# Two graph layers over 8 units a core: whole products behind W·a, a loaded by GpSimd, and a new written order on every engine

## The chip, the cores and the metric

The kernel runs on all 8 cores of one Trainium2 chip, each with its own share of the batch. The metric is the device time of the slowest core in microseconds (us).

## What is computed

The input x is 64 samples of 128 nodes and 256 features; adj is one 128x128 mask. Each core has 8 samples, called units here. Cut to what matters:

```python
def gat(x, W, a, beta, mask):            # first layer
    h = x @ W
    s1, s2 = h @ a[:256, 0], h @ a[256:, 0]
    e = leaky_relu(s1[:, :, None] + s2[:, None, :], 0.2) * mask
    return elu(softmax(e, 2) @ h + beta * h)

def transformer(x, w_qkv, w_proj, b_proj, gamma, bt, mask):   # second, 8 heads of 32
    q, k, v = heads(x @ w_qkv)
    p = softmax(where(mask == 0, -inf, q @ k.T * 32 ** -0.5))
    o = (p @ v) @ w_proj + b_proj
    return o + layernorm(o) * gamma + bt

h = relu(layernorm(x)); x = x + gat(h, W, a, beta, adj)
h = relu(layernorm(x)); x = x + transformer(h, ..., adj)
```

All of it is float32.

## The kernel before

One function, gat_transformer, writes every engine's instructions by hand. Units go in pairs (groups 0 to 3) that share tiles. Each engine has a block with small helpers (z_turn, gat_product, maxima, p_exp and so on), and below them a list of calls with unit numbers: that list is the engine's order. Nothing is scheduled by a planner at run time. An engine does its list strictly in turn and waits on counting semaphores; the dictionaries at the head of the file (P_EXPS, MAXIMA, SCORES and so on, made by turns()) say at which count a unit's result is there, and which engine does a piece that several can do (P_T_ACT and P_T_DVE for the copy of the turned p, for instance). The *_BANK lists give the PSUM bank of each product.

First layer, for each unit: DVE takes statistics and moments of x (layer_stats, layer_moments, L933 and L939), DVE or GpSimd centres it (centred, L945 or L1295), PE transposes it (z_turn, L354), ACT copies it with relu (h_copy, L724), PE multiplies by W and, in two more columns, by W·a (gat_columns, L360), ACT copies that (hw_copy, L737). PE turns s2 (s2_turn, L379), ACT adds s1 with leaky relu (leaky, L741), DVE masks and takes the maximum (e0_masked, negate_max_0), ACT exponentiates (p0_exp, L747), DVE inverts the sum (inverse_0), ACT or GpSimd scales (p0_scale), PE turns p0 (p0_turn, L386), DVE adds beta times the identity (p0_t_copy, L983), PE multiplies by h·W (att0, L390). ACT's h_exp (L757) and DVE's elu_low and elu_high (L989, L995) make x1.

Ahead of it PE turns W (w_turn, L331) and a (a_turn, L322) and multiplies them (w_times_a, L339); ACT's copies between are w_t_copy, a_copy and wa_copy. Units 0 and 1 use gat_product_without_sums for the 256 columns of W, and gat_sums for the two of W·a once wa_ready is there. keep_warm (L490) issues matmuls whose results nobody reads.

Second layer: statistics of x1, norm (DVE or GpSimd), z_turn, ACT's h_high (a rounded part in float32r, L730) and DVE's h_low (the remainder, L958). w_qkv is split likewise, by ACT (wq_high, L701) and by DVE or GpSimd (wq_low, L914 or L1265). Q, K and V of a pair are three products each (three_products, L313). Scores of a unit are 16 small matmuls in four banks (scores, L440); DVE adds the mask and takes minima (maxima, L1018), half a unit at a time; ACT exponentiates (p_exp, L779) into p, of which there are NP = 3 buffers; PE turns p (p_turn, L448), ACT or DVE copies it to p_t, also NP buffers (p_t_copy, L787 or L1026). PE multiplies with v (av, L465), the inverted sums are spread (inv_spread, L1034 or L1312), turned (inv_turn, L476) and copied; DVE multiplies (normalise, L1046), PE projects (proj, L481 and L484), DVE and GpSimd do the last layer norm and the sum, and SP or ACT stores. mask() (L905) makes the mask that maxima add; it is called once on DVE, just ahead of maxima(0, 1).

ACT's queue issues W, a, adj, beta, the last pair of x and w_qkv; SP's the rest. The release of buffers is by number: p_exp of unit u waits for the turn of p of unit u - NP, p_t_copy for av of unit u - NP, maxima of unit u for the exponentials of unit u - 2.

The start of PE's list before, as an example of the order:

```python
            z_turn(0, 1)
            w_times_a()
            gat_product_without_sums(0)
            pe.wait_ge(wa_ready, 1)
            keep_warm(6, 1)
            gat_product_without_sums(1)
            pe.wait_ge(wa_ready, 1)
            gat_sums(0)
            gat_sums(1)
```

## Time and profile before

| | us |
|---|---|
| median of 3 runs | 82.3 (81.9 to 82.59) |
| the profiled execution's own time | 82.32 |
| its span, slowest core (core 6) | 80.5 |
| spans of the other cores | 79.5 to 80.2 |
| busy PE / DVE / ACT / GpSimd | 73.1 / 64.6 / 58.0 / 42.7 |

The span is from the first to the last instruction of a core; the device time has 1.8 us around it. The granted clock of PE is 0.98 to 1.00 on every core. A busy PE is not PE at its peak, since the ends of matmuls are modelled. Idle time of an engine that others don't wait for costs nothing.

### The profile page before, as it was taken

The numbers are of one execution on the slowest core, as the hardware profiler recorded it, in microseconds if no ns is written. First come the engines' busy times: TensorE is split into PE (matmuls) and PEld (weight loads), VectorE is DVE, ScalarE is ACT, GpSimd is POOL, SyncE is SP. The second block draws the span as 40 slices with busy tenths as digits, with TensorE's granted clock in tenths as the row PEclk, the third lists the DMA queues.
The fourth block names the chain that finished last, engine by engine and source line by source line (L and its number), as shares of the span: only waits on it lengthen the run. The fifth ranks groups of instructions, "written<-read, shape, count | busy, mean of one in ns | idle before, by whom it ended". The sixth has DMA issues, their size and how long they took to land.

```text
span 80.5 us, 2113 instructions; the slowest of 8 cores (79.5 to 80.5 us)
## 1 busy us (share of the span) xinstructions
PE 73.1 (91%) x656; PEld 58.7 (73%) x656; DVE 64.6 (80%) x300; ACT 58.0 (72%) x220; POOL 42.7 (53%) x89
## 2 busy tenths in 40 slices
...
DMA packets 3525, 3.87 MB, mean 48 GB/s; under 512 B 310, under 2 KB 3258, under 8 KB 3514
## 3 DMA queue, kind: packets, MB, share of 16 engines
...
q10 hardware_dynamic: 1110, 1.51, 6.1%
...
HBM read 2.69 MB, written 1.05 MB: 46 GB/s over the span
## 4 chain that ended last, share of the span: by engine, by line
PE 67%; DVE 24%; issue 4%; POOLq 1%; ACT 0%; POOL 0%; DVEq 0%
PE bank L313 15%; PE bank L448 8%; PE bank L360 8%; PE bank L490 7%; DVE masked L1018 6%; PE score L440 5%; PE bank L484 4%; PE bank L354 4%; PE bank L390 3%; PE bank L465 3%; DVE stats L933 2%; DVE x L989 2%; DVE x L995 2%; PE bank L476 1%; DVE z L1058 1%
## 5 line engine op out<-in xcount | busy, mean ns | idle before, releaser
L779 ACT ACTIVATE p<-masked,neg_max 128x128 f32<-128x128 f32 x64 | 25.0, 411 | 0.0
L1018 DVE CUSTOM_DVE_ANT_0 masked<-score,mask_add 128x128 f32<-128x128 f32 x64 | 14.2, 287 | 0.9 <-PE score L440 0.8
L779 ACT ACTIVATION_READ_ACCUMULATOR p<-masked,neg_max 128x1 f32 x64 | 13.5, 211 | 0.0
L1277 POOL TENSOR_TENSOR var_eps<-moments,eps 128x1 f32<-128x1 f32 (+1 forms) x18 | 3.7, 205 | 15.3 <-DVE moments L939 15.3
L1290 POOL TENSOR_TENSOR rstd<-var_eps,minus_half 128x1 f32<-128x1 f32 (+1 forms) x18 | 11.2, 622 | 1.2
L313 PE MATMUL bank<-h_hi,wq_lo 128*128 128x256 f32 x32 | 9.6, 299 | 0.5 <-DVE h_lo L958 0.5
L448 PE MATMUL bank<-ident,p 128*128 128x128 f32 x64 | 9.4, 280 | 0.0
L313 PE MATMUL bank<-h_hi,wq_hi 128*128 128x256 f32 x32 | 9.0, 281 | 0.0
L313 PE MATMUL bank<-h_lo,wq_hi 128*128 128x256 f32 x32 | 9.0, 280 | 0.0
L490 PE MATMUL bank<-warm 128*128 128x512 bf16 x16 | 7.0, 539 | 1.4 <-DVE warm L1068 1.2
L448 PEld LDWEIGHTS bank<-ident,p 128*128 128x128 f32 x64 | 6.9, 140 | 1.5 <-issue 0.6
L787 ACT ACTIVATE p_t<-bank 128x512 f32<-128x512 f32 x11 | 6.4, 601 | 2.0 <-PE bank L448 2.0
L360 PE MATMUL bank<-wx,h 128*128 128x258 f32 (+2 forms) x36 | 7.8, 352 | 0.0
L484 PE MATMUL bank<-wp,inv_t 128*128 128x256 f32 x28 | 7.2, 379 | 0.0
L313 PEld LDWEIGHTS bank<-h_hi,wq_lo 128*128 128x128 f32 x32 | 6.0, 188 | 1.5 <-DVE h_lo L958 1.1
L360 PEld LDWEIGHTS bank<-wx,h 128*128 128x128 f32 x36 | 6.2, 190 | 0.8
L933 DVE BATCH_NORM_STATS2 stats<-xs 128x6 f32<-128x256 f32 x8 | 3.2, 420 | 3.9 <-DMA xs<-in_x_dram 3.9
L1312 POOL COPY inv_rep<-inv_sum 128x256 f32<-128x256 f32 x3 | 1.2, 396 | 9.3 <-DVE inv_sum L1030 9.3
L313 PEld LDWEIGHTS bank<-h_lo,wq_hi 128*128 128x128 f32 x32 | 6.0, 189 | 0.0
L313 PEld LDWEIGHTS bank<-h_hi,wq_hi 128*128 128x128 f32 x32 | 6.0, 189 | 0.0
L440 PE MATMUL score<-k,q 32*128 32x128 f32 x128 | 5.8, 296 | 0.0
L354 PE MATMUL bank<-ident,z 128*128 128x128 f32 x30 | 5.7, 284 | 0.2 <-DVE z L951 0.2
...
## 6 DMA issues: line engine op xcount, KB each, us to landing
...
```

What stands on the lines that cost most here:

```text
L313: mm = pe.matmul(dst, lhs(i, c), rhs(j, c), start=(n == 0), stop=(n == 3 * C - 1))
L354: mm = pe.transpose(bk[Z_BANK[k][u]][:, c * N:(c + 1) * N], z[u][:, c * P:(c + 1) * P], ident[:, :])
L360: mm = pe.matmul(bk[HW_BANK[u]][:, first:last], h[g][:, c, b * N:(b + 1) * N], wx[:, c, first:last], start=(c == 0), stop=(c == C - 1))
L440: mm = pe.matmul(bk[j][:, c * N:(c + 1) * N], q[g][rows, c, tok], k[g][rows, c, tok], start=True, stop=True)
L448: mm = pe.transpose(dst[:, i, :], p[u % NP][:, s * HC + i, :], ident[:, :])
L484: mm = pe.matmul(dst, o_t[u][:, c * N:(c + 1) * N], wp[:, c, :], start=False, stop=(c == C - 1))
L490: pe.matmul(bk[bank][:, :], warm[:, 0:P], warm[:, :], start=True, stop=True)
L779: ins = act.activation(p[u % NP][:, at, :], masked[u % 2][:, at, :], ACT.Exp, scale=-1.0, bias=neg_max[u][:, s, j, c:c + 1], accum_out=sum ...
L787: act.activation(p_t[u % NP][:, s * HC:(s + 1) * HC, :], heads(bk[PT_BANK[u, s]])[:, :, :], ACT.Copy).then_inc(p_t_act, 1)
L933: dve.bn_stats(stats[k][g][:, b, :], src).then_inc(stats_ready[k], 1)
L1018: ins = dve.tensor_tensor_reduce(masked[u % 2][:, s * HC + j * C + c, :], src[:, j, c, :], mask_add[:, :], 1.0, HIGHEST, ALU.add, ALU.min, ...
L1290: pool.tensor_tensor(rstd[k][g][:, cols], var_eps[k][g][:, cols], minus_half[:, cols], ALU.pow).then_inc(rstd_ready[k], 1)
```

## The change

Units 0 and 1 no longer have their products in two parts: both are gat_product, behind wa_ready. a is loaded through GpSimd's queue as its first instruction. NP goes from 3 to 4. All lists of calls, the tables of turns, the split of shared work between engines, and the PSUM banks are new. mask() is now called on DVE between the statistics of units 3 and 2 of the first layer. The helpers and every instruction's shape are as before. The diff, cut:

```diff
-P0_POOL = turns(1, 5, 7)
+P0_POOL = turns(0, 2, 5, 6, 7)
-P0_ACT = turns(0, 2, 3, 4, 6)
+P0_ACT = turns(1, 3, 4)
-WQ_LOW_POOL = turns(0, 2)
+WQ_LOW_POOL = turns(0, 1)
-WQ_LOW_DVE = turns(1)
+WQ_LOW_DVE = turns(2)
-V_ACT = turns(0, 2)
+V_ACT = turns(0, 1, 3)
-V_DVE = turns(1, 3)
+V_DVE = turns(2)
-K_ACT = turns(1, 2, 3)
+K_ACT = turns(0, 2)
-K_DVE = turns(0)
+K_DVE = turns(1, 3)
-P_T_ACT = turns((0, 1), (3, 1), (2, 1), (4, 0), (5, 0), (5, 1), (4, 1), (6, 1), (6, 0), (7, 0), (7, 1))
+P_T_ACT = turns((0, 1), (0, 0), (1, 0), (1, 1), (2, 1), (3, 1), (4, 0), (4, 1), (5, 1), (2, 0), (6, 0), (7, 1))
-P_T_DVE = turns((0, 0), (1, 0), (1, 1), (2, 0), (3, 0))
+P_T_DVE = turns((3, 0), (5, 0), (6, 1), (7, 0))
-INV_T_ACT = turns(4, 5, 6, 7)
+INV_T_ACT = turns(3, 4, 2, 6, 7)
-INV_T_DVE = turns(0, 3, 2, 1)
+INV_T_DVE = turns(0, 1, 5)
-AVS = turns(0, 1, 2, 3, 4, 5, 6, 7)
+AVS = turns(0, 1, 3, 4, 5, 2, 6, 7)
-SCORES = turns(0, 1, 2, 3, 5, 4, 6, 7)
+SCORES = turns(0, 1, 2, 3, 4, 5, 7, 6)
-P_EXPS = turns((0, 1), (0, 0), (1, 0), (1, 1), (2, 0), (3, 1), (3, 0), (2, 1), (5, 0), (4, 0), (4, 1), (5, 1), (6, 1), (6, 0), (7, 1), (7, 0))
+P_EXPS = turns((0, 1), (0, 0), (1, 0), (1, 1), (2, 1), (2, 0), (3, 0), (3, 1), (4, 0), (4, 1), (5, 0), (5, 1), (7, 0), (6, 1), (6, 0), (7, 1))
-NP = 3
+NP = 4
...
@@ -492,197 +492,190 @@
  pe.wait_ge(warm_ready, 1)
  keep_warm(7, 8)
  w_turn()
+ keep_warm(6, 2)
+ a_turn()
  pe.wait_ge(pool_const, 1)
  keep_warm(5, 1)
  z_turn(0, 0)
- keep_warm(6, 1)
- a_turn()
- keep_warm(4, 2)
+ w_times_a()
+ pe.wait_ge(h_ready, HS[0])
  z_turn(0, 1)
- w_times_a()
- gat_product_without_sums(0)
+ spread_beta()
+ pe.wait_ge(wa_ready, 1)
  pe.wait_ge(wa_ready, 1)
  keep_warm(6, 1)
- gat_product_without_sums(1)
- pe.wait_ge(wa_ready, 1)
- gat_sums(0)
- gat_sums(1)
+ gat_product(0)
+ gat_product(1)
+ s2_turn(0)
+ z_turn(0, 2)
  z_turn(0, 3)
- z_turn(0, 2)
- s2_turn(0)
- spread_beta()
  s2_turn(1)
  pe.wait_ge(h_ready, HS[3])
- keep_warm(4, 1)
+ keep_warm(4, 2)
  gat_product(3)
- pe.wait_ge(leaky_ready, LEAKYS[1])
  gat_product(2)
+ p0_turn(0)
+ s2_turn(3)
+ z_turn(0, 4)
+ p0_turn(1)
  z_turn(0, 5)
- s2_turn(3)
- p0_turn(0)
- z_turn(0, 4)
- pe.wait_ge(p0_t_ready, P0_T_COPIES[0])
- keep_warm(5, 1)
  att0(0)
+ pe.wait_ge(leaky_ready, LEAKYS[3])
+ att0(1)
+ gat_product(5)
  s2_turn(2)
- p0_turn(1)
  gat_product(4)
- pe.wait_ge(leaky_ready, LEAKYS[2])
- att0(1)
+ pe.wait_ge(exp_ready, H_EXPS[0])
+ pe.wait_ge(x1_ready, X1S[0])
  z_turn(0, 6)
- s2_turn(4)
- pe.wait_ge(x1_ready, X1S[0])
- gat_product(5)
- z_turn(0, 7)
  s2_turn(5)
  pe.wait_ge(x1_ready, X1S[1])
- keep_warm(6, 1)
+ z_turn(0, 7)
+ s2_turn(4)
+ pe.wait_ge(h_ready, HS[6])
+ keep_warm(5, 1)
+ gat_product(6)
+ pe.wait_ge(leaky_ready, LEAKYS[5])
+ gat_product(7)
+ z_turn(1, 0)
+ s2_turn(6)
  p0_turn(2)
  p0_turn(3)
- pe.wait_ge(leaky_ready, LEAKYS[5])
- z_turn(1, 0)
+ z_turn(1, 1)
  att0(2)
- gat_product(7)
- pe.wait_ge(h_lo_ready, H_LOWS[0])
- gat_product(6)
- z_turn(1, 1)
- s2_turn(7)
- pe.wait_ge(x1_ready, X1S[2])
- p0_turn(4)
+ pe.wait_ge(leaky_ready, LEAKYS[6])
  att0(3)
- p0_turn(5)
- att0(4)
  wait_wq(0)
  wait_h1(0)
  q_product(0)
+ wait_wq(1)
+ k_product(0)
+ s2_turn(7)
+ wait_wq(2)
+ pe.wait_ge(q_act, Q_ACT[0])
+ v_product(0)
  pe.wait_ge(leaky_ready, LEAKYS[7])
- att0(5)
- s2_turn(6)
- wait_wq(1)
- pe.wait_ge(exp_ready, H_EXPS[4])
- pe.wait_ge(x1_ready, X1S[4])
- k_product(0)
- wait_wq(2)
- pe.wait_ge(leaky_ready, LEAKYS[6])
- v_product(0)
+ p0_turn(4)
  wait_qk(0)
  scores(0)
- p0_turn(7)
+ p0_turn(5)
  z_turn(1, 3)
+ att0(4)
  pe.wait_ge(v_act, V_ACT[0])
+ z_turn(1, 2)
+ att0(5)
+ pe.wait_ge(h_hi_ready, H_HIGHS[3])
+ pe.wait_ge(h_lo_ready, H_LOWS[3])
  p0_turn(6)
- z_turn(1, 2)
- att0(7)
- att0(6)
  wait_h1(1)
  k_product(1)
- pe.wait_ge(exp_ready, H_EXPS[7])
- pe.wait_ge(x1_ready, X1S[7])
+ pe.wait_ge(p0_t_ready, P0_T_COPIES[6])
  q_product(1)
- pe.wait_ge(k_act, K_ACT[1])
- z_turn(1, 5)
- pe.wait_ge(x1_ready, X1S[6])
- z_turn(1, 4)
- v_product(1)
  pe.wait_ge(max_ready, MAXIMA[0, 0])
  scores(1)
- wait_h1(2)
- q_product(2)
- pe.wait_ge(v_dve, V_DVE[1])
+ pe.wait_ge(k_dve, K_DVE[1])
  p_turn(0, 1)
+ pe.wait_ge(x1_ready, X1S[5])
  p_turn(0, 0)
- z_turn(1, 7)
+ pe.wait_ge(q_act, Q_ACT[1])
+ att0(6)
...
@@ -690,7 +683,6 @@
         @block.scalar
         def _(act):
  act.dma_start(wx[:, :, 0:D], gat_w.rearrange("(c p) f -> p c f", p=P)).then_inc(w_loaded, 16)
- act.dma_start(a_sb[:, :], gat_a.rearrange("(i d) a -> i (d a)", i=2)).then_inc(a_loaded, 16)
  act.dma_start(adj_sb[:, :], adj).then_inc(adj_loaded, 16)
  act.dma_start(beta_row[:, :], gat_beta.rearrange("(a n) -> a n", a=1)).then_inc(beta_loaded, 16)
  act.dma_start(xs[3][:, :, :], x[3 * PAIR:4 * PAIR, :, :].rearrange("b n d -> n b d")).then_inc(x_loaded[4], 16)
@@ -800,102 +792,102 @@
  w_t_copy()
  a_copy()
  h_copy(0)
+ wa_copy()
  h_copy(1)
- wa_copy()
  hw_copy(0)
  hw_copy(1)
+ leaky(0)
  h_copy(3)
- leaky(0)
+ leaky(1)
  h_copy(2)
- leaky(1)
  p0_exp(0)
+ p0_exp(1)
  hw_copy(3)
- p0_scale(0)
- p0_exp(1)
+ p0_scale(1)
+ hw_copy(2)
  leaky(3)
- hw_copy(2)
  h_copy(4)
  h_copy(5)
  h_exp(0)
+ h_exp(1)
+ wq_high(0)
+ wq_high(1)
+ hw_copy(5)
  leaky(2)
- wq_high(1)
  hw_copy(4)
+ h_copy(6)
+ h_copy(7)
+ leaky(5)
+ p0_exp(3)
  p0_exp(2)
- h_exp(1)
- p0_exp(3)
  leaky(4)
- hw_copy(5)
- p0_scale(2)
+ hw_copy(6)
  p0_scale(3)
- leaky(5)
- wq_high(0)
- h_copy(7)
+ hw_copy(7)
  h_high(0)
- h_copy(6)
+ leaky(6)
+ h_high(1)
+ wq_high(2)
+ h_exp(2)
+ h_exp(3)
+ bias_high()
+ p0_exp(5)
  p0_exp(4)
- h_exp(2)
- p0_exp(5)
- hw_copy(7)
+ q_copy(0)
  p0_scale(4)
- hw_copy(6)
- h_high(1)
- h_exp(3)
+ k_copy(0)
  leaky(7)
- h_exp(4)
- wq_high(2)
- bias_high()
- q_copy(0)
- h_exp(5)
- leaky(6)
+ v_copy(0)
  p0_exp(6)
  p0_exp(7)
- p0_scale(6)
- v_copy(0)
  h_high(3)
  h_high(2)
- h_exp(7)
+ h_exp(4)
+ p_exp(0, 1)
+ h_exp(5)
+ p_exp(0, 0)
+ q_copy(1)
+ p_t_copy(0, 1)
+ p_exp(1, 0)
...
@@ -1073,179 +1065,181 @@
  centred(0)
  layer_stats(0, 1)
  layer_moments(0, 1)
- centred(1)
+ layer_stats(0, 3)
+ mask()
+ beta_identity()
  layer_stats(0, 2)
- layer_stats(0, 3)
  layer_moments(0, 2, 3)
  centred(3)
  centred(2)
  layer_stats(0, 4)
  layer_stats(0, 5)
- layer_moments(0, 4, 5)
- centred(4)
+ layer_stats(0, 6)
  dve.wait_ge(adj_loaded, 16)
  e0_masked(0)
- beta_identity()
+ layer_moments(0, 4, 5)
  negate_max_0(0)
+ e0_masked(1)
+ centred(5)
+ negate_max_0(1)
+ inverse_0(0)
+ centred(4)
  layer_stats(0, 7)
- e0_masked(1)
- inverse_0(0)
- negate_max_0(1)
- layer_stats(0, 6)
+ inverse_0(1)
  layer_moments(0, 6, 7)
  dve.wait_ge(beta_ready, 1)
  p0_t_copy(0)
- inverse_0(1)
+ centred(7)
+ p0_t_copy(1)
+ centred(6)
  e0_masked(3)
- centred(6)
- p0_t_copy(1)
  elu_low(0)
+ elu_low(1)
+ elu_high(0)
+ elu_high(1)
+ layer_stats(1, 0)
+ layer_moments(1, 0)
  e0_masked(2)
- elu_high(0)
+ layer_stats(1, 1)
  negate_max_0(2, 3)
- layer_stats(1, 0)
- wq_low(1)
- layer_moments(1, 0)
- elu_low(1)
+ layer_moments(1, 1)
+ norm(0)
  inverse_0(2, 3)
- e0_masked(4)
- elu_high(1)
- layer_stats(1, 1)
- norm(0)
- layer_moments(1, 1)
+ norm(1)
+ e0_masked(5)
  p0_t_copy(2)
  p0_t_copy(3)
- e0_masked(5)
+ h_low(0)
+ h_low(1)
+ e0_masked(6)
+ wq_low(2)
+ elu_low(2)
+ e0_masked(4)
  negate_max_0(4, 5)
- h_low(0)
- elu_low(2)
+ elu_high(2)
+ elu_low(3)
+ layer_stats(1, 2)
+ elu_high(3)
  inverse_0(4, 5)
- elu_high(2)
- layer_stats(1, 2)
- p0_t_copy(4)
- h_low(1)
- p0_t_copy(5)
- elu_low(3)
- e0_masked(7)
- elu_low(4)
- elu_high(3)
- elu_high(4)
  layer_stats(1, 3)
  layer_moments(1, 2, 3)
- layer_stats(1, 4)
- elu_low(5)
- e0_masked(6)
+ e0_masked(7)
+ norm(3)
  negate_max_0(6, 7)
- elu_high(5)
- k_copy(0)
+ p0_t_copy(4)
+ dve.wait_ge(mask_ready, 1)
+ maxima(0, 1)
  inverse_0(6, 7)
- layer_stats(1, 5)
- norm(3)
- bias_low()
- layer_moments(1, 4, 5)
- p0_t_copy(7)
- p0_t_copy(6)
+ p0_t_copy(5)
  h_low(3)
  h_low(2)
- elu_low(7)
+ elu_low(4)
+ elu_high(4)
+ p0_t_copy(6)
+ layer_stats(1, 4)
+ maxima(0, 0)
+ k_copy(1)
+ elu_low(5)
+ bias_low()
+ elu_high(5)
+ maxima(1, 0)
+ inverse(0)
+ layer_stats(1, 5)
+ inv_spread(0)
+ p0_t_copy(7)
+ layer_moments(1, 4, 5)
+ maxima(1, 1)
...
@@ -1330,61 +1324,54 @@
  add_eps(0, 0)
  inverse_std(0, 0)
  add_eps(0, 1)
+ centred(1)
  inverse_std(0, 1)
  add_eps(0, 2, 3)
  inverse_std(0, 2, 3)
- centred(5)
  add_eps(0, 4, 5)
+ p0_scale(0)
  inverse_std(0, 4, 5)
- centred(7)
- p0_scale(1)
  add_eps(0, 6, 7)
  inverse_std(0, 6, 7)
+ wq_low(0)
  add_eps(1, 0)
  negate_mean(0)
  inverse_std(1, 0)
+ negate_mean(1)
  add_eps(1, 1)
- negate_mean(1)
  inverse_std(1, 1)
- norm(1)
+ p0_scale(2)
+ wq_low(1)
+ ln_beta_less_one()
+ x1_beta(0)
  p0_scale(5)
- wq_low(0)
- wq_low(2)
  add_eps(1, 2, 3)
+ negate_mean(2, 3)
  inverse_std(1, 2, 3)
- negate_mean(2, 3)
  norm(2)
+ x1_beta(1)
...
```

In the rest of the second layer, units run 0, 1, 3, 4, 5, 2, 6, 7 behind the scores, where before they ran 0 to 7 in turn; unit 2's second half is turned after unit 5's. K's copy for the last pair moves to DVE and V's to ACT. SP stores unit 2 after unit 5.

## Rows read from the trace of the kernel before

**Rows 1.** The page: busy time, share of the span, instructions.

```profile
PE 73.1 (91%) x656; PEld 58.7 (73%) x656; DVE 64.6 (80%) x300; ACT 58.0 (72%) x220; POOL 42.7 (53%) x89
```

**Rows 2.** Windows: us, then busy us of PE, PEld, DVE, ACT, POOL; granted clock.

```profile
20.00:32.60 12.60, 12.43 (x91) 10.23 (x91) 11.30 (x43) 10.36 (x33) 7.97 (x17) 1.00 0.01 2
32.60:76.30 43.70, 42.46 (x477) 35.65 (x476) 39.76 (x203) 36.29 (x155) 23.78 (x43) 1.00 0.06 20
```

**Rows 3.** Chain of waits in order of time: start us, us, what.

```profile
5.62 0.43 PE bank L490
...
7.90 0.79 PE bank L339 x8
...
9.88 1.65 PE bank L360 x12
...
12.90 1.74 PE bank L360 x8
...
34.62 1.06 DVE mask_add L905
```

**Rows 4.** Timeline of the start: start us, us, what [idle before].

```profile
1.23 0.58 ACTq L693 DMA_DIRECT2D a_sb<-in_L_gnn_a_dram  x1
...
7.49 0.75 DVE L933 BATCH_NORM_STATS2 stats<-xs 128x6 f32<-128x256 f32 x2 [1.21 <-DMA xs<-in_x_dram]
...
11.12 0.92 ACT L737 ACTIVATE hw<-bank,rstd 128x258 f32<-128x258 f32 x2 [2.22 <-PE bank L360]
```

**Rows 5.** Groups by line: count, busy us, mean ns of one, idle before.

```profile
L701 ACT ACTIVATE wq_hi<-wq 128x512 fp32r<-128x512 f32 x3 | 1.9, 626 | 0.0
...
L1265 POOL TENSOR_TENSOR wq_lo<-wq,wq_hi 128x512 fp32r<-128x512 f32 x2 | 2.6, 1282 | 1.3 <-ACT wq_hi L701 1.3
...
L1295 POOL TENSOR_SCALAR z<-xs,moments 128x256 f32<-128x256 f32 x2 | 2.4, 1220 | 3.0 <-DVE moments L939 3.0
```

**Rows 6.** Timeline of the graph layer, all engines.

```profile
17.82 0.15 DVE L972 TENSOR_REDUCE neg_max<-max 128x2 f32<-128x2 f32 x1
...
18.40 0.36 ACT L757 ACTIVATE exp_h<-bank 128x256 f32<-128x256 f32 x1
...
25.08 0.39 PE L313 MATMUL bank<-h_hi,wq_lo 128*128 128x256 f32 x1
```

**Rows 7.** Timeline of PE: the second group's K product.

```profile
32.59 0.39 PE L313 MATMUL bank<-h_hi,wq_lo 128*128 128x256 f32 x1
```

**Rows 8.** Timeline of PE, block after block.

```profile
49.14 0.37 PE L313 MATMUL bank<-h_hi,wq_lo 128*128 128x256 f32 x1
...
52.16 0.73 PE L440 MATMUL score<-k,q 32*128 32x128 f32 x16
52.82 0.66 PE L448 MATMUL bank<-ident,p 128*128 128x128 f32 x4
...
53.45 0.37 PE L481 MATMUL bank<-bias_parts,pick 128*128 128x256 f32 x1
...
54.52 1.04 PE L448 MATMUL bank<-ident,p 128*128 128x128 f32 x8
...
55.92 0.64 PE L465 MATMUL score<-p_t,v 128*32 128x128 f32 x16
56.52 1.08 PE L448 MATMUL bank<-ident,p 128*128 128x128 f32 x8
```

**Rows 9.** Waits of PE from 32.6 to 76.3 us.

```profile
PE bank L481 <- DVE inv_t L1046: 0.5, 1, 0.5
PE bank L313 <- DVE h_lo L958: 0.5, 1, 0.5
```

**Rows 10.** One line of DVE: durations ns, smallest, median, largest.

```profile
L1034 DVE COPY inv_rep<-inv_sum x5: 294/294/743, 48.4 to 72.7; 128x256 f32<-128x256 f32 x5
```

**Rows 11.** Timeline of the end.

```profile
74.51 0.42 DVE L1046 TENSOR_TENSOR inv_t<-bank,inv_t 128x256 f32<-128x256 f32 x1
...
75.22 1.02 PE L484 MATMUL bank<-wp,inv_t 128*128 128x256 f32 x4
```

More of the change, by code:

```diff
@@ L298, in _ @@
             store(1)
-            store(2)
             store(3)
@@ L302, in _ @@
             store(5)
+            store(2)
             store(6)
@@ L595, in _ @@
             wait_qk(1)
[L596 removed]
+            pe.wait_ge(p_t_act, P_T_ACT[1, 0])
             scores(2)
[L598 to L607 removed]
@@ L639, in _ @@
+            pe.wait_ge(p_t_act, P_T_ACT[1, 1])
+            q_product(2)
+            pe.wait_ge(p_t_act, P_T_ACT[2, 1])
+            inv_turn(1)
+            scores(3)
+            pe.wait_ge(res_ready, RESIDUALS[0])
+            z_turn(1, 7)
+            pe.wait_ge(inv_t_dve, INV_T_DVE[1])
+            v_product(2)
+            pe.wait_ge(h_hi_ready, H_HIGHS[7])
+            pe.wait_ge(h_lo_ready, H_LOWS[7])
+            z_turn(1, 6)
             av(1)
-            pe.wait_ge(y_ready, CENTRES[0])
```

413 lines of the change are left out of this document (197 added, 216 removed).

## The prediction

> **What bounds the kernel now.** I read the page first [rows 1]: PE is busy 91% of the span, DVE 80%, ACT 72%, GpSimd 53%. One engine leads, and two others are close behind it. The windows place this [rows 2]: between 20 and 32.6 us PE is busy 12.43 of 12.60 us with DVE at 11.30, and between 32.6 and 76.3 us PE has 42.46 of 43.70 with DVE at 39.76 and ACT at 36.29. Through most of the span the order of PE's work is therefore what counts, and a reordering can win only what PE stands idle, or lose it by a new wait. The chain of waits [rows 3] shows that it passes through PE's products, warm-up matmuls included, and through one instruction of DVE that is long for its size, the mask. The waits of PE [rows 9] are short: 0.5 us each for the low half of h and for the last normalisation. At the start PE and ACT wait for one another: ACT is idle 2.22 us ahead of the first copy of h·W [rows 4], because the first two units' products stand in two parts and the two columns of sums come last [rows 3].
>
> I follow PE through three marks, and at each note what work it still owes in comparison with before: A, the first matmul of the first Q product, now 25.08 us [rows 6]; B, the first matmul of K for the second pair, now 32.59 us [rows 7]; C, the end of the last projection, 75.22 + 1.02 = 76.24 us [rows 11].
>
> **Start, to mark A.** Before, the transposes of W end at 5.62 and a warm-up matmul there takes 0.43 us [rows 3]. After the change two of these follow, then the transposes of a (0.25 us, taken as two of the transposes in [rows 8], below), one more warm-up, and those of z(0): 7.4 us. W times a takes 0.79 [rows 3]: 8.15. Then come z(1) and beta, about 0.25 each, and one warm-up at the faster pace, 0.2: the whole products begin at 8.9. Two of them take 1.74 as in the chain [rows 3] and end at 10.65. Before, the split ones end at 9.88 + 1.65 = 11.53 [rows 3]. The lead is 0.9 us, and the first copy of h·W runs at 9.9 where it was 11.12 [rows 4].
>
> The load of a itself moves from ACT's queue, which it occupied for 0.58 us [rows 4], to GpSimd's. Everything behind it on ACT's queue, the adjacency, beta, the last pair of x and w_qkv, starts 0.5 us earlier; none of these is what PE waits for, so I take nothing, between nothing and 0.3 us of gain. GpSimd's constants stand behind the issue; the identity matrix has to be there only at the transposes of W, over 2 us later. The cost is between nothing (a lands before 6.5 us) and a rival below. The Trainium skill, page "DMA: Bandwidth & Descriptors", section "Anatomy of one DMA", gives about 2.0 us fixed for a transfer issued by GpSimd; an estimate by that page is a landing near 3 us, so no wait, and no run here shows such a transfer yet.
>
> Half of the lead is spent at once. DVE now runs the mask between the statistics of units 3 and 2: 1.06 us on the chain [rows 3]. The statistics of 3 can't start before x lands, 7.49 us [rows 4]. From there: 0.4 for them (two take 0.75 [rows 4]), 1.06 mask, 0.4 statistics of 2, and 1.2 for beta's identity, two moments and two centrings, an estimate at 0.2 to 0.35 each by DVE's pace: z(2) is ready at 10.6, just as PE asks for it. With its transposes, the copy of h(3) behind two other steps of ACT and two warm-ups, product 3 starts at 12.45 where it was 12.90 [rows 3]: the lead is 0.45 us. Unit 1's centring by GpSimd takes 1.22 [rows 5] and is ready at 7.4, ahead of its turn.
>
> Next ACT takes both exponentials of the first two units together: the second runs near 16.5 instead of 18.40 [rows 6]. But two high halves of w_qkv (0.63 each [rows 5]) then stand ahead of the scores of units 2 and 3, so their maxima come at 19.5 instead of 17.82 [rows 6]. GpSimd spends 1.28 us on a low half [rows 5] ahead of the variance of unit 0, and unit 1's normalisation on DVE stands behind a reciprocal that needs both late exponentials: 21.75. From there transposes, high half on ACT, low half on DVE, 0.4 to 0.9 each with its queue: mark A at 24.1, 1.0 us earlier. Three transposes and one attention product (0.8 us) that were done before A are now owed.
>
> **Mark A to B.** Q and K take 1.5 us each, by 24 matmuls in 3.02 us [rows 8]: 27.1. V waits a little for Q's copy and ends at 28.75, the scores (0.66, 52.16 to 52.82 [rows 8]) at 29.6. Then attention of unit 5 waits some 0.6 us, because DVE now takes the first half of the second softmax's maxima ahead of it. I get B at 32.15, 0.44 us earlier. Owed there: two attention products and a transpose that were done, 1.05 us. Lead and debt leave PE 0.6 us behind.
>
> **Mark B to C.** The block list is the same but for the order: 9 products of 1.51, 7 scores of 0.66, 8 projections of 1.07 (53.45 to 54.52), 8 products with v of 0.60, 16 transposes of p at 0.44 and 8 of the inverse at 0.26 (two of each in 1.40, 54.52 to 55.92 [rows 8]), 4 transposes of z of 0.25: 13.6 + 4.6 + 8.6 + 4.8 + 7.0 + 2.1 + 1.0 = 41.7 us. Before, 32.59 + 41.7 = 74.3, and C is 76.24, so 1.95 us are waits. After, ACT's first exponential of the second layer starts near 31.7, where DVE's mask alone ended at 35.68 [rows 3]. ACT and DVE then run ahead of PE, which removes waits as that of [rows 9] for h; the last normalisation's wait of 0.6 stays, and the walk through the new order meets some 0.65 more, around the attention of unit 7 and the later low halves. Sum: 32.15 + 41.7 + 1.05 + 1.25 = 76.15, 0.09 earlier.
>
> The rest has no price of its own. Four buffers instead of three for p and its turned copy: no wait in the rows is for such a buffer, so they give nothing unless the new order needs them; between 0 and 0.3 us. Copies that change engine (one more turned p on ACT, one fewer K, one more V): their sum stays within 0.3 us on either engine, beside PE. The end behind C, statistics to store, has the same instructions: 0.
>
> In terms: lead at B -0.44, debt +1.05, waits -0.70, total -0.09 us. The profiled execution took 82.32 us (span 80.5 and 1.8 around it), the same as the median of 82.3: forecast 82.2 us. What this measurement tells from no change is about 1%, 0.8 us: 81.5 to 83.1.
>
> **Rivals.** *PE's short gaps shrink: faster.* The blocks' 41.7 holds hand-overs between them: one pair of transposes of p and of the inverse takes 0.63 us (52.82 to 53.45) and the next ones 0.70 [rows 8], so 0.035 a block, and over some 60 blocks 2.1 us. If ACT and DVE are 3 us ahead, half of that and half a microsecond of the waits that I left in go: 82.2 - 1.6 = 80.6 at the far end, 81.2 as its own value. For it: ACT starts the big softmax 4 us earlier. Against: the hand-overs stand in the rows even where PE waits for nobody.
>
> *DVE becomes the bound from 29 to 46 us: slower.* In that stretch DVE has, without a gap in my walk, the last four units' additions and statistics, and from 30 us the maxima too; PE's waits (attention 5 and 7, low halves of units 4 and 5) all end on it. It decides once DVE's sequence runs more than 3% longer than I took it. The row for the contention: the same copy takes 294 ns and once 743 ns, beside GpSimd [rows 10]; three such are 1.35 us. Time 82.2 + 1.4 = 83.6. Against: before, DVE is at 90 and 91% over both long stretches [rows 2] without holding PE up for more than 0.5 us at once [rows 9]. The Trainium skill, page "SBUF — State Buffer", section "SBUF: two separate sides", calls the ports shared by VectorE and GpSimd an exclusive lock held for a whole instruction. By that rule each of the long GpSimd steps (1.28 us) could hold DVE up once, 2 us in sum and some 84.2; the trace agrees for the one copy.
>
> *a comes late: slower.* PE's transposes of a now stand ahead of everything; if a lands at 8 us, 1.5 us after its turn, the lead of 0.9 turns into 0.6 lost: 82.2 + 1.2 = 83.4. For it: 2 KB in small pieces; against: five microseconds are given to it.
>
> *The whole products bring nothing.* If z(2) and z(3) come later than 11.2 us, the lead ends there, A is 24.6 and the time 82.7, inside the forecast's own range.
>
> **How the numbers follow.** Forecast and the last rival, within 1%: 0.38. Faster by over 1%: 0.37. Slower: 0.25, of it 0.19 by DVE and 0.06 by a. Two orders of this length walked are good to 1 us either way. The range reaches to the faster rival's far end, 80.6, and beyond DVE's 83.6 to 83.8; the forecast's own range is 81.5 to 83.1.
>
> **What would show it.** First copy of h·W at 9.9 us; product 3 at 12.45; the first Q product at 24.1; K of the second pair at 32.15 with two attention products behind it; the first maxima of the second softmax at 30; the last projection ending at 76.15; waits of PE on DVE for attention 5. I am wrong if A is off by more than 0.5 us, if PE waits over 2 us between B and C, or if the transposes of a wait for a DMA.

## The result, and the profile after

The changed kernel takes 82.12 us (median of 4) beside 82.43 us for the kernel before on the same chip. The ratio is 0.987, 95% interval 0.982 to 0.992: about 1.0 us faster. Executions of one kernel come in a fast and a slow state, and all ratios in this document are of fast ones (here 81.36 and 81.45 us of the changed kernel), while the medians take in both. The forecast was 82.2 us, within a range of 80.6 to 83.8 us.

The profiled execution of the changed kernel took 84.56 us, since DVE on its core 4 stood 4.42 us for x (82.8 us there, 78.8 to 79.8 us on the seven others). So the rows of after below are those of core 5, unless another core is named, and they are read against core 5 of before. There A is 24.44, B 31.91 and C 75.59, 0.65 us under the marks of core 6, which the rows and the forecast above are taken from. What lies between two marks is the same on every core to 0.1 us, but for a few cores that the table below names, and on that most of what follows rests.

The timeline of the start of core 5 after (start us, us, what, [idle before]):

```profile
1.24 0.79 POOL L1242 DMA_DIRECT2D a_sb<-in_L_gnn_a_dram  x1 [0.81 <-POOLq L1412]
...
6.41 0.21 PEld L322 LDWEIGHTS bank<-ident,a_sb 2*128 2x128 f32 x2 [0.84 <-DMA a_sb<-in_L_gnn_a_dram]
...
7.15 0.32 DVE L897 TENSOR_SCALAR mask_add<-adj_sb 128x128 f32<-128x128 f32 x1
...
8.78 1.91 PE L360 MATMUL bank<-wx,h 128*128 128x258 f32 x8
9.85 0.48 ACT L729 ACTIVATE hw<-bank,rstd 128x258 f32<-128x258 f32 x1 [1.12 <-PE bank L360]
10.72 0.48 ACT L729 ACTIVATE hw<-bank,rstd 128x258 f32<-128x258 f32 x1 [0.39 <-PE bank L360]
...
12.23 1.91 PE L360 MATMUL bank<-wx,h 128*128 128x258 f32 x8
```

And the end of the split products and product 3 on core 5 of before:

```profile
9.06 1.81 PE L360 MATMUL bank<-wx,h 128*128 128x256 f32 x12
...
12.09 1.91 PE L360 MATMUL bank<-wx,h 128*128 128x258 f32 x8
```

The first copy of h·W runs at 9.85 (core 5 of before: 10.47), but the products of the first two units end at 10.69 where they ended at 10.87, and product 3 starts at 12.23 where it started at 12.09: of the lead nothing is left by then. The mask takes 0.32 us here and 0.21 on seven of the eight cores, where its row had 1.06 [rows 3]. The loading of PE's weights stands 0.84 us for a, while PE still runs the two warm-up matmuls ahead of it.

The timeline of core 5 from mark A on:

```profile
22.60 1.36 POOL L1301 TENSOR_TENSOR xs<-x,lnb_m 128x512 f32<-128x512 f32 x1 [0.15 <-POOL lnb_m L1265]
...
22.74 1.77 DVE L906 TENSOR_TENSOR wq_lo<-wq,wq_hi 128x512 fp32r<-128x512 f32 x1
22.76 0.36 PE L313 MATMUL bank<-h_hi,wq_lo 128*128 128x256 f32 x1
...
25.09 0.15 DVE L964 TENSOR_REDUCE neg_max<-max 128x2 f32<-128x2 f32 x1
...
26.07 0.57 ACT L753 ACTIVATE q<-bank 128x512 f32<-128x512 f32 x1
...
26.79 0.36 PE L313 MATMUL bank<-wq_hi,h_lo 128*128 128x256 f32 x1 [0.82 <-ACT q L753]
...
29.40 0.29 DVE L1010 CUSTOM_DVE_ANT_0 masked<-score,mask_add 128x128 f32<-128x128 f32 x1 [0.29 <-PE score L440]
...
30.93 0.40 ACT L771 ACTIVATE p<-masked,neg_max 128x128 f32<-128x128 f32 x1
...
31.31 0.39 PE L313 MATMUL bank<-h_hi,wq_lo 128*128 128x256 f32 x1
```

Mark A is at 22.76, B at 31.31, and the big softmax starts at 30.93 (core 5 of before: 36.05). PE's long wait in this stretch is at V, which wants Q's copy (a short one of 0.3 us at attention 5 follows). Read it backwards: Q's copy stands behind the exponentials of units 4 and 5 on ACT, these wait for DVE's maximum (25.09), and DVE came to it late because its low half of w_qkv took 1.77 us beside a GpSimd step of 1.36.

Windows (columns as in [rows 2]), first B to C on core 5 of before, then two of core 5 after:

```profile
31.91:75.59 43.68, 42.49 (x477) 35.72 (x476) 39.75 (x202) 36.31 (x155) 23.73 (x43) 1.00 0.06 20
```

```profile
20.00:31.30 11.30, 10.12 (x79) 8.28 (x77) 9.43 (x41) 8.57 (x29) 7.58 (x13) 1.00 0.00 1
31.30:74.90 43.60, 42.92 (x483) 36.33 (x481) 39.51 (x204) 37.20 (x157) 20.94 (x41) 1.00 0.06 20
```

PE's waits of core 5 after from 21 to 76 us (in total, times, longest), and the end:

```profile
PE bank L313 <- ACT q L753: 0.8, 1, 0.8
PE bank L481 <- DVE inv_t L1038: 0.5, 1, 0.5
PE bank L390 <- DVE p_t L975: 0.3, 1, 0.3
```

```profile
73.85 1.03 PE L484 MATMUL bank<-wp,inv_t 128*128 128x256 f32 x4
```

From B to C, PE is busy 42.92 of 43.60 us, 98% where it was 97%; before B it is less full than it was, 10.12 of 11.30 (12.43 of 12.60 in [rows 2]). The wait for the low half of h [rows 9] is gone, the one for the last normalisation stays at 0.5, and C is at 74.88: 0.71 us earlier on the same core, which the interval of the ratio (0.4 us either way) allows.

### The profile page after: what moved, and what is told of

It reads as the page before. It is cut to its first block, busy times and chain, and to the rows that moved or that the text cites. A ratio compares the mean times of both kernels' runs of the same rounds, so it can differ in the third digit from the quotient of the medians.

```text
span 82.8 us, 2086 instructions; the slowest of 8 cores (78.8 to 82.8 us)
## 1 busy us (share of the span) xinstructions
PE 73.3 (89%) x646; PEld 58.7 (71%) x647; DVE 62.6 (76%) x301; ACT 58.1 (70%) x220; POOL 41.1 (50%) x89
## 3 DMA queue, kind: packets, MB, share of 16 engines
q10 hardware_dynamic: 1106, 1.51, 5.7%
HBM read 2.69 MB, written 1.05 MB: 45 GB/s over the span
## 4 chain that ended last, share of the span: by engine, by line
PE 55%; DMA 11%; DVE 9%; ACT 8%; POOL 7%; issue 5%; SPq 1%; POOLq 1%; DVEq 0%
PE bank L313 18%; DMA xs<-in_x_dram 11%; PE score L440 6%; PE bank L448 6%; PE bank L484 5%; PE bank L360 4%; PE bank L465 4%; PE bank L390 3%; PE bank L354 2%; POOL exp_h L1317 2%; ACT p L739 2%; DVE wq_lo L906 2%; PE bank L476 2%; POOL exp_h L1322 2%; PE score L448 2%
## 5 line engine op out<-in xcount | busy, mean ns | idle before, releaser
L771 ACT ACTIVATION_READ_ACCUMULATOR p<-masked,neg_max 128x1 f32 x64 | 12.3, 192 | 0.0
L1301 POOL TENSOR_TENSOR xs<-x,lnb_m 128x512 f32<-128x512 f32 x4 | 5.2, 1300 | 8.1 <-DVE x L987 7.9
L360 PE MATMUL bank<-wx,h 128*128 128x258 f32 x28 | 8.3, 446 | 0.2 <-ACT h L716 0.2
L313 PE MATMUL bank<-h_hi,wq_lo 128*128 128x256 f32 x28 | 8.4, 299 | 0.0
L313 PE MATMUL bank<-h_hi,wq_hi 128*128 128x256 f32 x28 | 7.9, 281 | 0.0
L313 PE MATMUL bank<-h_lo,wq_hi 128*128 128x256 f32 x28 | 7.8, 280 | 0.0
L448 PE MATMUL bank<-ident,p 128*128 128x128 f32 x48 | 7.3, 277 | 0.0
L448 PEld LDWEIGHTS bank<-ident,p 128*128 128x128 f32 x48 | 5.4, 141 | 1.0 <-issue 0.4
L729 ACT ACTIVATE hw<-bank,rstd 128x258 f32<-128x258 f32 x7 | 3.4, 482 | 3.5 <-PE bank L360 3.4
L484 PEld LDWEIGHTS bank<-wp,inv_t 128*128 128x128 f32 x32 | 5.5, 190 | 0.4
```

Source lines behind the costliest of these rows:

```text
L313: mm = pe.matmul(dst, lhs(i, c), rhs(j, c), start=(n == 0), stop=(n == 3 * C - 1))
L360: mm = pe.matmul(bk[HW_BANK[u]][:, first:last], h[g][:, c, b * N:(b + 1) * N], wx[:, c, first:last], start=(c == 0), stop=(c == C - 1))
L448: mm = pe.transpose(dst[:, i, :], p[u % NP][:, s * HC + i, :], ident[:, :])
L484: mm = pe.matmul(dst, o_t[u][:, c * N:(c + 1) * N], wp[:, c, :], start=False, stop=(c == C - 1))
L771: ins = act.activation(p[u % NP][:, at, :], masked[u % 2][:, at, :], ACT.Exp, scale=-1.0, bias=neg_max[u][:, s, j, c:c + 1], accum_out=sum ...
L1301: pool.tensor_tensor(xs[g][:, :, :], x1[g][:, :, :], lnb_m1[:, :].unsqueeze(1).broadcast_to([P, PAIR, D]), ALU.add).then_inc(x1b_ready, 1)
```

## The experiments

Twelve kernels ran, each timed in five rounds against the kernel before. The table gives each ratio and three distances read from the timelines, as medians over the eight cores: from the first Q product (A) to the first exponential of the big softmax, from there to the end of the last projection (C), and both together. They agree within 0.1 us on all eight cores, but for e2, e4 and e7, where one to three cores stand off by 0.2 to 1.1 us.

| kernel | ratio, 95% | A (us) | A to exp | exp to C | A to C |
|---|---|---|---|---|---|
| before | 1 | 24.46 | 11.62 | 39.53 | 51.16 |
| after | 0.9873 (0.9824 to 0.9922) | 22.90 | 8.17 | 43.98 | 52.15 |
| e1 before, mask at the start | 0.9933 (0.9908 to 0.9959) | 24.84 | 11.62 | 38.86 | 50.50 |
| e2 after, mask late | 0.9889 (0.9836 to 0.9942) | 23.78 | 7.27 | 43.96 | 51.23 |
| e3 before, whole products | 0.9975 (0.9941 to 1.001) | 24.51 | 11.63 | 39.51 | 51.16 |
| e4 after, a through ACT | 0.986 (0.9823 to 0.9898) | 22.63 | 8.18 | 43.98 | 52.17 |
| e5 before, additions later | 1.0 (0.9979 to 1.0021) | 24.31 | 11.63 | 39.69 | 51.31 |
| e6 before, four buffers | 0.9988 (0.997 to 1.0006) | 24.99 | 11.62 | 39.51 | 51.15 |
| e7 after, addition later | 0.9872 (0.9837 to 0.9906) | 22.56 | 7.11 | 45.02 | 52.14 |
| e8 after, maxima later | 0.9967 (0.9942 to 0.9992) | 22.77 | 9.35 | 43.59 | 52.93 |
| e9 after, addition in a free place | 0.9737 (0.9706 to 0.9768) | 22.64 | 7.11 | 43.98 | 51.08 |
| e10 after, both additions there | 0.9741 (0.97 to 0.9782) | 22.75 | 7.11 | 43.98 | 51.09 |
| e11 before, mask and whole | 0.991 (0.9853 to 0.9968) | 24.78 | 11.63 | 38.86 | 50.49 |
| e12 after, products split | 1.0005 (0.9987 to 1.0023) | 23.89 | 8.17 | 43.98 | 52.16 |

A itself moves by 0.3 us or so from core to core and run to run with the landing of x, so small differences of A alone say little. A to C holds the owed work too: it may be compared among kernels of one order, not across the two.

**The mask (e1, e2, e5).** In e1 the call mask() goes into the old order where the change has it; in e2 it goes back in the new one; in e5 it stays, and GpSimd's steps beside it move. The number of x1_beta is that of the pair.

```diff
e1, DVE (before)             e5, GpSimd (before)
      layer_stats(0, 2)      -    x1_beta(1)
+     mask()                 -    x1_beta(3)
...                          ...
      elu_high(6)                 norm(7)
-     mask()                 +    x1_beta(1)
                             +    x1_beta(3)
```

> The kernel before, with the mask made at the start of DVE's list, behind the statistics of unit 2, where GpSimd is idle, instead of just ahead of the first maxima. Theory (contention): the 1.13 us that the mask took at 34.5 us were 0.2 us of work and a wait for GpSimd's addition beside it; at the start it takes 0.2 to 0.3 us and the first maxima come 1.0 us earlier. If PE's second layer hangs on ACT's start, the time falls by 0.5 to 1.0 us (ratio 0.988 to 0.994). Rival (my prediction's sizes): the mask takes 1.1 us wherever it stands, the statistics behind it come 1.1 us later and the time stays or grows by up to 0.5 us (ratio 1.000 to 1.006).

> The kernel after, with the mask back just ahead of the first maxima of the second layer; nothing else. Theory: the front to the first Q product doesn't move by more than 0.3 us, the first maxima come 0.3 us later (no long GpSimd work beside it) up to 1.1 us (if it meets an addition of GpSimd), and PE's block list absorbs most of it: ratio to before 0.987 to 0.994. Rival (moving the mask is the whole gain): the time returns to that of before, ratio 0.998 to 1.003.

> The kernel before, with one edit on GpSimd alone: the two additions x1_beta of units 1 and 3 stand behind the centring of unit 7 instead of just ahead of it, so that no GpSimd step of 1.28 us runs beside DVE's mask. The mask keeps its old place. Theory (the mask is 0.2 us of work, and the rest of its 1.1 us was DVE held up by GpSimd): mask_add takes 0.2 to 0.35 us in its old place near 34.5, the first exponential of the big softmax starts 0.5 to 0.9 us earlier, first Q product to last projection 50.4 to 50.8 us instead of 51.16, ratio 0.990 to 0.997. Rival (the mask costs 1.1 us wherever it is next to the maxima, and only its place at the start made it cheap): mask 1.0 to 1.1, stretch 51.1 to 51.2, ratio 0.999 to 1.001.

The old place of the mask, first in the kernel before, core 5, then in e5:

```profile
33.61 2.53 POOL L1307 TENSOR_TENSOR xs<-x,lnb_m 128x512 f32<-128x512 f32 x2
33.86 1.13 DVE L905 TENSOR_SCALAR mask_add<-adj_sb 128x128 f32<-128x128 f32 x1
```

```profile
34.50 0.22 DVE L905 TENSOR_SCALAR mask_add<-adj_sb 128x128 f32<-128x128 f32 x1
...
41.99 1.30 POOL L1307 TENSOR_TENSOR xs<-x,lnb_m 128x512 f32<-128x512 f32 x1
43.22 0.41 POOL L1312 COPY inv_rep<-inv_sum 128x256 f32<-128x256 f32 x1
...
43.77 0.41 PE L476 MATMUL bank<-ident,inv_rep 128*128 128x128 f32 x2 [0.65 <-POOL inv_rep L1312]
```

With GpSimd's additions out of the way the mask takes 0.22 us in the same place; beside them 1.13. So 0.9 of its 1.1 us was DVE held up by GpSimd: the theory on its length holds. On the time e5 missed: the stretch came out 0.15 us longer, not 0.6 shorter. PE's wait for the low half of h [rows 9] is gone here too, but the additions, three in a row now, hold GpSimd's spread of the inverse sums, and PE waits 0.65 us for that. In e1, where the mask runs beside no GpSimd step (0.21 us) and the additions stay where they were, neither happens, and A to C shrinks by 0.66 us. It doesn't come through the first exponential, which stands 11.62 us behind A in all three; it comes behind it (39.53 to 38.86): PE's wait for the low half of h, which DVE makes behind the maxima [rows 9], is gone from e1's list.

Put back late in the changed kernel (e2), the mask costs nothing of its own, 0.25 us with no GpSimd addition beside it. There A comes 0.9 us later, and yet the first exponential where it was (31.21 and 31.07), so what holds A is not on the way to it. Ahead of A, on core 6:

```profile
20.78 1.51 DVE L943 TENSOR_SCALAR z<-x,neg_mean,rstd 128x256 f32<-128x256 f32 x1 [0.34 <-issue]
20.87 1.27 POOL L1259 TENSOR_TENSOR wq_lo<-wq,wq_hi 128x512 fp32r<-128x512 f32 x1
```

```profile
20.64 0.41 DVE L943 TENSOR_SCALAR z<-x,neg_mean,rstd 128x256 f32<-128x256 f32 x1
```

The last row is the same normalisation on that core of the changed kernel. There DVE started it 0.18 us ahead of GpSimd's scaling of unit 2 (20.82). In e2 that scaling was already running (20.54 to 20.91) when DVE's row begins, and GpSimd's next step followed at 20.87, so DVE came second. What makes DVE start later in e2 (its idle time there is put down to issue) was not followed; in time the two kernels can't be told apart (0.9889 and 0.9873). The mask at the start costs PE nothing: product 3 starts 1.50 us behind the second copy of h·W on seven cores of e2 and on six of the changed kernel, with the mask ahead of it or without.

**Whole or split (e3, e11, e12).** The change's first part alone in the old order, with the mask in the old order, and undone in the new one (there with bank 2 for the first product, since bank 6 holds W times a):

```diff
e3, e11 (before; e12 the other way round)
-    gat_product_without_sums(0)
     pe.wait_ge(wa_ready, 1)
     keep_warm(6, 1)
-    gat_product_without_sums(1)
-    pe.wait_ge(wa_ready, 1)
-    gat_sums(0)
-    gat_sums(1)
+    gat_product(0)
+    gat_product(1)
```

> The kernel before, with the first two units' products whole behind W a's columns; nothing else. Theory: PE issues 8 small matmuls fewer, the first copy of h W comes 0.9 us earlier, and of it 0.3 to 0.6 us reach the end, as later parts of the first layer wait for other things: ratio 0.993 to 0.997. Rival (the front lead is lost before the second layer): ratio 0.999 to 1.001. Rival (the whole 0.9 us arrives): 0.989.

> The kernel before with two parts of the change together: the mask at the start of DVE's list, and the first two graph products whole behind the W a columns. Theory (the mask is worth 0.66 us behind the first Q product, and the whole products nothing before it, as each did alone): first Q product to last projection 50.5 us, first Q product no earlier than in the kernel before (24.1 to 24.8), ratio 0.989 to 0.995. What is left to the changed kernel's ratio, 0.0 to 0.6%, then belongs to the new orders. Rival (the 0.5 us at the start survive once the mask no longer stands at the front of the second layer): ratio 0.984 to 0.988, as the changed kernel.

> The changed kernel with the first two graph products in two parts again, as in the kernel before: the columns of h W first, the two columns of sums of both behind them (and the first product in a bank of its own, since its old one holds W times a). It undoes the first part of the change alone, in the new order. Theory (the whole products release the first copy of h W half a microsecond earlier, and unlike in the old order the new one keeps it): first copy of h W 0.4 to 0.7 us later than the changed kernel's 9.2 to 10.2, first Q product 0.3 to 0.6 us later than 22.76, ratio 0.991 to 0.995. Rival (it is lost before the first Q product here too, as it was when the whole products were put into the kernel before): first Q product within 0.1 us of 22.8, ratio 0.986 to 0.989.

e3 on core 5, then e12 on core 3:

```profile
8.36 0.17 ACT L711 ACTIVATE wx<-bank 128x4 f32<-128x4 f32 x1 [0.41 <-PE bank L339]
...
8.59 0.39 PE L490 MATMUL bank<-warm 128*128 128x512 bf16 x1 [0.27 <-ACT wx L711]
...
8.82 1.91 PE L360 MATMUL bank<-wx,h 128*128 128x258 f32 x8
9.89 0.48 ACT L734 ACTIVATE hw<-bank,rstd 128x258 f32<-128x258 f32 x1 [1.35 <-PE bank L360]
10.77 0.48 ACT L734 ACTIVATE hw<-bank,rstd 128x258 f32<-128x258 f32 x1 [0.40 <-PE bank L360]
```

```profile
7.32 0.17 ACT L708 ACTIVATE wx<-bank 128x4 f32<-128x4 f32 x1 [0.40 <-PE bank L339]
...
7.80 1.13 PE L360 MATMUL score<-wx,h 128*128 128x256 f32 x4
...
8.99 1.02 PE L360 MATMUL bank<-wx,h 128*128 128x256 f32 x4
...
9.85 0.50 PE L360 MATMUL score<-wx,h 128*128 128x2 f32 x4
...
10.21 0.59 PE L360 MATMUL bank<-wx,h 128*128 128x2 f32 x4
10.39 0.48 ACT L731 ACTIVATE hw<-score,rstd 128x258 f32<-128x258 f32 x1 [2.40 <-PE score L360]
```

Split products need eight more matmuls for the sums: 7.80 to 10.80 is 3.0 us with the warm-up matmul between them, and whole ones with theirs take 2.14 (8.55 to 10.69 on core 5 of after). What the split buys is that PE starts on h·W before W·a is there. In the old order it needs that: the columns come at 8.1 on core 5 of before and at 8.4 in e3, PE has nothing else, and e3's whole products start 0.9 us after the split ones did (8.82 for 7.90 on core 5). The first copy comes 0.6 earlier, but the second ends only 0.14 earlier (11.25 for 11.39), and A doesn't move. The new order has put z(1) and beta into that gap; the columns are there in time, the split buys nothing and costs its 0.86 us. Undone, all of the change's gain is gone: A 1.0 us later, the ratio 1.0005. I had expected half of that. It is the price in this list: product 3 comes 1.0 us later and all behind it follows at the same distance; an order made for split products in the new kernel wasn't run. In the old order with the mask too (e11) the products again bring nothing: 50.49 us behind A as in e1.

**a through ACT's queue (e4).** One line of GpSimd's moves to ACT, behind W's load.

> The kernel after, with a loaded from ACT's queue behind W as before. Theory: a lands later than 5 us through GpSimd and PE waits 0.2 to 0.9 us for it; from ACT's queue it lands earlier, the first product starts 0.2 to 0.7 us earlier, but x and w_qkv land up to 0.5 us later; the time falls by 0.1 to 0.4 us (ratio to before 0.982 to 0.987). Rival (the load's queue is worth nothing or the move was a gain): the ratio is 0.988 to 0.994.

PE has no wait for a then, and the time is that of the changed kernel (0.986 and 0.9873, intervals nearly the same). The ratio lies in the range that I gave for a gain, but the first copy of h·W runs only 0.14 us earlier (9.69 and 9.83, medians of the cores), within what x's landing moves it: which queue loads a makes no difference that shows.

**Four buffers (e6).** NP = 4 in the kernel before.

> The kernel before with four buffers for p and its turned copy instead of three, all orders as before. Theory (the buffers are a condition of the new order, nothing waits for one in the old): first Q product to last projection 51.1 to 51.2 us on every core as before, ratio 0.999 to 1.001. Rival (the fourth buffer carries a part of the gain): the stretch is 0.3 us shorter or more, ratio 0.996 or less.

No median distance moved by more than 0.03 us. The buffers serve the new order: with three, the exponentials of unit 5's first half would wait for the turn of the half of unit 2 that PE's list has behind the turn of unit 5 that needs them, so neither could go on. That is read from the code; it wasn't run.

**What limits the second layer (e7, e8, e9, e10).** GpSimd's addition for the first pair moves, and the first maxima move.

```diff
e7, e9 GpSimd (after)                  e8, DVE (after)
     ln_beta_less_one()                -    dve.wait_ge(mask_ready, 1)
-    x1_beta(0)                        -    maxima(0, 1)
     p0_scale(5)                            inverse_0(6, 7)
...                                         p0_t_copy(5)
     norm(2)                                h_low(3)
+    x1_beta(0)   # e7                      h_low(2)
     x1_beta(1)                        +    dve.wait_ge(mask_ready, 1)
     p0_scale(6)                       +    maxima(0, 1)
     p0_scale(7)
+    x1_beta(0)   # e9
```

e10 is e9 with x1_beta(1) behind x1_beta(0) as well.

> The changed kernel with one edit on GpSimd: the addition x1_beta of unit 0 stands behind the normalisation of unit 2, just ahead of unit 1's addition, so that it doesn't run beside DVE's low half of unit 2's w_qkv. Theory (contention for the ports that DVE and GpSimd share is what holds the stretch from the first Q product to K of the second pair): wq_lo of DVE takes 0.7 us instead of 1.77 near 22.4, V no longer waits 0.8 us for the copy of Q, K of the second pair 0.4 to 0.8 us earlier after the first Q product, last projection 0.3 to 0.8 us earlier, ratio 0.978 to 0.984. Rival (normalisation and addition of GpSimd only change places and another step of DVE is hit instead, or the lead is spent before the end): stretch from the first Q product to the last projection within 0.15 us of 52.15, ratio 0.986 to 0.989.

> The changed kernel with DVE's first two maxima of the big softmax behind the low half of h of unit 2 instead of ahead of attention 5's steps. Theory of the prediction (attention 5 waits some 0.6 us because DVE takes the maxima first; the early start of ACT's exponentials is worth less than that): K of the second pair comes 0.3 to 0.6 us earlier, the first exponential starts 1.0 to 1.5 us later than 30.9, last projection 0.1 to 0.4 us earlier, ratio 0.982 to 0.986. Rival (ACT's head start is what removed the waits of the second stretch): K of the second pair no more than 0.3 us earlier and from there to the last projection 0.5 us or more longer than 43.57, ratio 0.988 to 0.994.

> The changed kernel with one edit on GpSimd: the addition x1_beta of unit 0 stands behind the scaling of unit 7's weights of the first softmax, where GpSimd has nothing to do for some 4 us, instead of in its old place (beside DVE's low half) or just ahead of unit 1's addition (where it held up the scaling of unit 6, 1.0 us of PE). Theory (the short waits of PE add up, and each that goes without another in its place is time won): from the first Q product to the last projection 51.2 to 51.6 us instead of 52.15, ratio 0.977 to 0.982. Rival (the next wait, on ACT's or DVE's list, takes the gain as it did in the run before): 52.0 to 52.3 us, ratio 0.986 to 0.989.

> As the run before it, with unit 2's addition (the second pair's) in the same free place too, so that neither of the two stands ahead of the scaling of units 6 and 7. Theory (GpSimd is late by its queue there): those weights are scaled as soon as their sums are there, first Q product to last projection another 0 to 0.3 us shorter. Rival (two additions of 2.5 us together in the free place run beside DVE's additions of the first layer, which take 0.76 instead of 0.41 us then, and delay GpSimd's own moments of units 4 and 5): 0.2 to 0.8 us longer than with the one addition moved.

e7, then e9, both on core 5:

```profile
21.88 0.69 DVE L906 TENSOR_TENSOR wq_lo<-wq,wq_hi 128x512 fp32r<-128x512 f32 x1
...
27.22 2.50 POOL L1301 TENSOR_TENSOR xs<-x,lnb_m 128x512 f32<-128x512 f32 x2
...
30.39 0.30 PE L386 MATMUL bank<-ident,p 128*128 128x128 f32 x1 [0.97 <-POOL p L1311]
```

```profile
22.52 0.69 DVE L906 TENSOR_TENSOR wq_lo<-wq,wq_hi 128x512 fp32r<-128x512 f32 x1
...
29.26 0.72 POOL L1311 TENSOR_SCALAR p<-p,inv_sum 128x128 f32<-128x128 f32 x2
...
29.94 1.56 POOL L1301 TENSOR_TENSOR xs<-x,lnb_m 128x512 f32<-128x512 f32 x1
...
72.67 1.02 PE L484 MATMUL bank<-wp,inv_t 128*128 128x256 f32 x4
```

e7's theory was right on the wait and wrong on the time. The low half takes 0.69 us, V waits no more, the big softmax starts 1.06 us sooner after A, and A to C is what it was: the addition now stands ahead of the scaling of unit 6's weights, and PE waits 0.97 us for that. In e9 it stands where GpSimd has nothing else to do. Both waits are gone, PE's list from 21 us on has only the last 0.5 and 0.3, and the 1.06 us reach the end: 0.9737, 2.6% under the kernel before and about 1.1 us under the changed one. It is the best version of this study. The second addition in that place (e10) changes nothing.

e8 tests a step of the prediction. With the first maxima behind attention 5's steps, PE's 0.3 us for them go from the list of waits, but B comes no earlier for it (8.53 us behind A, 8.55 in the changed kernel), and the big softmax starts 1.18 us later: 0.8 us are lost of A to C, and all but 0.3% of the change's gain. ACT's head start is worth more than PE's gaps there, the rival's case. It isn't so everywhere. In the changed kernel, e2, e4, e9, e10 and e12 the end lies 43.98 us behind the first exponential (column exp to C), but in all of these and in e7 it also lies 43.6 us behind B. In e7 the two part: the exponential comes 1.06 us sooner, B stays 8.54 us behind A, and the end stays with B. So an exponential that comes early buys nothing by itself, while one that is late costs (e8, 44.4 us from B to C), and what e9 gained is B: 7.49 us behind A. Which of ACT (busy 37.20 of 43.60), DVE (39.51) and PE (42.92) sets the stretch to the end no run here separates.

## Why the prediction was right, and where it missed

The range held the result, and all terms of the sum had their sign. But the likeliest case was no change that can be told (82.2 us, chance 0.38), and what came is the other case, faster by over 1% (0.37): the ratio times the 82.32 us that the sum began with is 81.3 us, 0.9 below the forecast and just outside its own range of 81.5 to 83.1.

- **The sum, B to C.** On core 5 the lead at B is 0.60 (forecast 0.44) and the lead at C 0.71 (forecast 0.09). The debt was right: the two attention products that are done behind B now take 0.44 and 0.63 us from their start to the next one's, with the turn that goes with them 1.1 (forecast 1.05); the rows are below. So the term for waits, -0.70 in the sum, was mis-sized: it came to -1.2. By the windows PE's idle time from B to C falls from 1.19 (the sum had 1.95) to 0.66 (1.25), that is by 0.53, while its busy time grows by only 0.42 us with 1.1 of work added. The other 0.67 us are thus shorter hand-overs in the rest of the list, for which the sum had nothing. The 0.65 us of new waits around attention 7 and the later low halves didn't come: the wait of 0.3 is ahead of B, and behind B PE's list has 0.5 alone.
- **The start.** On the clock the forecast looks right: the whole products from 8.9 to 10.65 ran 8.78 to 10.69, the first copy at 9.85 for 9.9, the transposes of a at 6.41 for 6.5. That is partly luck, since the forecast was made on core 6 and core 5 was 0.65 us earlier even before. The lead is what the sum counts: 0.9 was forecast at the end of the products and 0.45 at product 3, and core 5 had 0.18 and then -0.14. On core 6 product 3 came at 12.82 for a forecast of 12.45; before, it started there at 12.74 (the 12.90 of [rows 3] is a row of the chain).
- **The mask at 1.06 us.** I took elapsed time for a price. It is 0.2 us of work, and the rest of its row was DVE waiting beside GpSimd in that one place. But it isn't what spent the lead, as e2 shows.
- **Product 3 to A is the stretch that failed.** It takes 10.53 us where it took 12.34 (core 5), and the forecast had 11.65; all of the lead of 1.68 us at A (forecast 1.0) arises there. On core 6 the maxima of units 2 and 3 came at 19.23, near the forecast's 19.5, but unit 1's normalisation at 20.64 (the row under e2) and not at 21.75. The whole products don't make this stretch shorter, as e12 has 10.53 too, and with the mask late (e2) it is 11.4. Which of the moves in the new lists does make it shorter no run separates.
- **a's landing.** The Trainium skill, "DMA: Bandwidth & Descriptors", section "Anatomy of one DMA", led to an estimate near 3 us. The measurement decides: 5.1 us from issue to landing on core 5, at 6.3, and 3.8 to 5.3 us on the others. My bound for no cost was 6.5, and it held (e4); the rival needed a at 8 us.
- **Four buffers**, forecast at 0 to 0.3 us: 0.1%, inside the interval (e6).
- **Attention 5** was to wait 0.6 us behind the maxima: it waits 0.3, and the order that makes it wait is worth 0.8 us (e8). V's wait for Q's copy was foreseen, its 0.8 us and the cause not: DVE's low half beside GpSimd's addition. It takes most of what A had gained over the forecast, so that the lead at B is near the forecast's again. It was the one price of "DVE becomes the bound" that showed; nothing like that rival's 1.4 us did.
- **The rivals.** "The whole products bring nothing" is refuted in the new order (e12), though their lead ends at product 3 there as this rival had it: the split ones would have been 1.0 us behind. In the old order nothing speaks against it (e3). "PE's short gaps shrink" gave 81.2, and 81.3 was measured, by its mechanism in part: it had 1.05 us of hand-overs between B and C, and 0.67 were found. With 0.16 us more lead at B, and less 0.17 for waits and 0.04 for the debt, that is all that C gained over the forecast.
- **The signs of being wrong.** Two of the three named came: A was off by more than 0.5 us (1.68 us earlier and not 1.0; 23.34 and not 24.1 on core 6), and the transposes of a waited for a DMA (0.84 us, at no price that shows). PE's waits between B and C stayed far under 2 us.

The attention products behind B, core 5 after, each with the row that follows it:

```profile
35.90 0.60 PE L390 MATMUL bank<-hw,p_t 128*128 128x256 f32 x2
36.34 0.27 PE L386 MATMUL bank<-ident,p 128*128 128x128 f32 x1
...
39.23 0.70 PE L390 MATMUL bank<-hw,p_t 128*128 128x256 f32 x2
39.86 0.73 PE L440 MATMUL score<-k,q 32*128 32x128 f32 x16
```

The tile view of a in after, core 5:

```profile
DMA to landing us min/median/max: 5.1/5.1/5.1
```

The Trainium skill, "SBUF — State Buffer", section "SBUF: two separate sides", calls the shared ports an exclusive lock for a whole instruction. The trace agrees, and on core 6 of after one sees it go to and fro:

```profile
23.32 0.69 DVE L906 TENSOR_TENSOR wq_lo<-wq,wq_hi 128x512 fp32r<-128x512 f32 x1
23.37 1.78 POOL L1301 TENSOR_TENSOR xs<-x,lnb_m 128x512 f32<-128x512 f32 x1 [0.15 <-POOL lnb_m L1265]
...
23.93 1.52 DVE L981 SCALAR_TENSOR_TENSOR x<-exp_h,xs 128x256 f32<-128x256 f32 x1
```

Here DVE was 0.05 us ahead and kept its 0.69; GpSimd waited (1.78 for 1.27), and DVE's next step waited for GpSimd (1.52 for 0.41). A to C is 52.14 us on this core and 52.12 on core 5, where GpSimd came first. The estimate of 2 us in sum from this rule was too much here: the meeting that e9 takes away cost 1.06 us of A to C, and the one in e2 nothing that the time shows.
